# Experts' rows stored by slot and gathered onto the bias in SBUF, with casts and key loads in small packets

## The diff under test

1. Packets: the weights of the experts and of the values lie in DRAM in four parts per row, and the casts write SBUF rows in four pieces of 1024 bf16 (values and experts alike); `kvsp` has the group as its first axis, so a key load has a piece of 2048 elements for each group. The casts follow every third group, not every fourth.
2. No bias stores. The B chunks move behind the expert tiles (groups 206 to 224, and for the last four rows between the output chunks) and are copied straight into `y1`, the SBUF buffer of the sum.
3. An expert tile is stored by SyncE to its own slots (`yslots`), with no add. GpSimd then makes two gathers a row block that add from `yslots` onto `y1`: first expert, then second.
4. The loads of z and of the first four x blocks for the output stage are issued by GpSimd, those of the sum's rows are gone.
5. T and H start at group 64, O at 222.

```diff
-B_FROM, B_TO = 1, 56
-CH_FROM, CH_TO = 66, 204
-O_FROM, O_TO = 226, 316
+CH_FROM, CH_TO = 64, 204
+B_FROM, B_TO = 206, 224
+O_FROM, O_TO = 222, 316
...
-    wv_d = dt("wv", [2, 128, KI * 512], F32, kind="ExternalInput")
+    wv_d = dt("wv", [2, 4, 128, KI * 128], F32, kind="ExternalInput")
...
-    we_d = dt("we", [2 * KI, 128, NE * 512], F32, kind="ExternalInput")
+    we_d = dt("we", [2 * KI, 4, 128, NE * 128], F32, kind="ExternalInput")
...
-    kv_d = dt("kvsp", [C2, 128, NQG, 4, 512], BF16)
+    kv_d = dt("kvsp", [NQG, C2, 128, 4, 512], BF16)
...
-    y_d = dt("ysum", [SO + 128, D], F32)
+    y_d = dt("yslots", [NTILE * 128, D], F32)
...
-    chunks = [("B", rc, half) for rc in range(RCO) for half in range(2)]
-    NBIAS = len(chunks)
-    chunks.append(("T", 0, 0))
+    chunks = [("T", 0, 0)]
     for k in range(NTILE):
...
     NLAST = len(chunks)
-    chunks += [("O", rc, half) for rc in range(ROWS_IN) for half in range(2)]
+    chunks += [("B", rc, half) for rc in range(ROWS_IN) for half in range(2)]
+    NBIAS = len(chunks)
+    for rc in range(ROWS_IN):
+        chunks += [("O", rc, 0), ("O", rc, 1)]
+        if rc >= 4 and rc + 8 < RCO:
+            chunks += [("B", rc + 8, 0), ("B", rc + 8, 1)]
     NCH = len(chunks)
+    biases = [ch[1:] for ch in chunks if ch[0] == "B"]
     chunk_no = {ch: c for c, ch in enumerate(chunks)}
...
-    stage = [{"B": 0, "T": 1, "H": 1, "O": 2}[chunks[p[0]][0]]
-             for p in pieces]
-    windows = [(B_FROM, B_TO), (CH_FROM, CH_TO), (O_FROM, O_TO)]
+    stage = [(p[0] >= NLAST) + (p[0] >= NBIAS) for p in pieces]
+    windows = [(CH_FROM, CH_TO), (B_FROM, B_TO), (O_FROM, O_TO)]
...
     z_at = {n: b for b, n in z_of.items()}
-    first_y = group_of[NLAST - 1] + 4
+    first_y = group_of[NLAST - 1] + 1
...
     NZ = (NQG - 1) * C2
-    assert first_y < z_at[NZ] and group_of[NLAST] > first_y + 8
+    assert first_y < z_at[NZ] and group_of[NLAST] >= first_y
...
         silu_at.setdefault(group_of[chunk_no[("O", rc, 0)]], []).append(rc + 2)
-    silu_at.setdefault(group_of[NLAST] - 4, []).insert(0, 0)
-    silu_at.setdefault(group_of[NLAST] - 3, []).insert(0, 1)
+    for rc in range(2):
+        silu_at.setdefault(group_of[NBIAS] - 1, []).insert(rc, rc)
     silu_at.setdefault(group_of[NCH - 1] + 1, []).extend(
...
             E.dma_start(
-                out=kv[n][:, kv_base[n]:kv_base[n] + 2048 * (qg + 1)],
-                in_=kv_d[w, :, 0:qg + 1].rearrange("p g c r -> p (g c r)")
+                out=kv[n][:, kv_base[n]:kv_base[n] + 2048 * (qg + 1)]
+                .rearrange("p (g c) -> p g c", g=qg + 1),
+                in_=kv_d[0:qg + 1, w].rearrange("g p c r -> p g (c r)")
             ).then_inc(s_kv[n % C2], 16)
...
-        def bias_row(c):
-            rc, half = chunks[c][1:]
-            return yst[rc % 2][:, half * 512:(half + 1) * 512]
-
-        def store_bias(E, c):
-            rc, half = chunks[c][1:]
-            wait_chunk(E, c)
-            E.dma_start(out=y_d[rc * 128:(rc + 1) * 128,
-                                half * 512:(half + 1) * 512],
-                        in_=bias_row(c)).then_inc(s_yb[c % 4], 16)
-
-        def load_sum(E, rc):
-            if rc >= 12:
-                E.wait_ge(s_fin, rc - 11)
-            E.dma_start(out=y1[rc], in_=y_d[rc * 128:(rc + 1) * 128, :]
-                        ).then_inc(s_yg[rc // 4], 16)
+        def store_rows(E, k):
+            for half in range(2):
+                wait_chunk(E, chunk_no["H", k, half])
+            E.dma_start(out=y_d[k * 128:(k + 1) * 128, :], in_=yst[k % 2]
+                        ).then_inc(s_yo[k % 2], 16)
...
-        def wait_bias_free(E, c):
-            if c >= 4:
-                E.wait_ge(s_yb[c % 4], 16 * (c // 4))
-            elif c < 2:
+        def wait_row_free(E, k):
+            if k >= 2:
+                E.wait_ge(s_yo[k % 2], 16 * (k // 2))
+            elif k == 0:
                 E.wait_ge(s_vout[2], 16 * (RC // 2 // 3))
...
-        def wait_row_free(E, k):
-            if k >= 2:
-                E.wait_ge(s_yo, 16 * (k - 1))
-            elif k == 0:
-                for i in range(4):
-                    E.wait_ge(s_yb[i], 16 * (NBIAS // 4))
+        def wait_sum_free(E, rc):
+            if rc >= 12:
+                E.wait_ge(s_fin, rc - 11)
+            else:
+                E.wait_ge(s_mh, 2 * NTILE)
+
+        def y1_half(rc, half):
+            return y1[rc][:, half * 512:(half + 1) * 512]
...
             E.dma_start(out=xc[rc % 4], in_=x_d[rc * 128:(rc + 1) * 128, :]
-                        ).then_inc(s_xc[rc % 4], 16)
+                        ).then_inc(s_xc[rc] if rc < 4 else s_xc[4 + rc % 4],
+                                   16)
...
                 for c in sum(chunk_at[b - 1], []) if b >= 1 else []:
-                    if chunks[c][0] == "B":
-                        store_bias(E, c)
-
-                if b == first_y:
-                    E.wait_ge(s_mh, 2 * NTILE)
-                    E.wait_ge(s_yo, 16 * NTILE)
-                    for w in range(C2):
-                        load_z(E, w)
-                    for rc in range(4):
-                        load_xc(E, rc)
-                if first_y <= b < first_y + ROWS_IN:
-                    load_sum(E, b - first_y)
+                    if chunks[c][0] == "H" and chunks[c][2] == 1:
+                        store_rows(E, chunks[c][1])
                 for rc in out_at.get(b, []):
...
                         load_xc(E, rc + 4)
-                    if rc + 12 < RCO:
-                        load_sum(E, rc + 12)
-
             for rc in range(ROWS_IN, RCO):
...
             elif kind == "B":
-                E.wait_ge(s_mb, c + 1)
-                wait_bias_free(E, c)
-                E.copy(bias_row(c), p).then_inc(s_ca, 1)
+                E.wait_ge(s_mb, biases.index((k, half)) + 1)
+                wait_sum_free(E, k)
+                E.copy(y1_half(k, half), p).then_inc(s_ca, 1)
             else:
...
         def act_silu(E, rc):
-            E.wait_ge(s_yg[rc // 4], 16 * 4)
+            E.wait_ge(s_g2[rc % 4], 16 * (rc // 4 + 1))
             E.activation(y1[rc], y1[rc], AF.Silu).then_inc(s_sil, 1)
...
         def cast_block(E, j):
-            E.dma_start(out=we[j][:, :], in_=we_d[j]).then_inc(s_we, 16)
+            E.dma_start(out=we[j][:, :].rearrange("p (s c) -> p s c", s=4),
+                        in_=we_d[j].rearrange("s p c -> p s c")
+                        ).then_inc(s_we, 16)
...
-        def add_rows(E, c):
-
-            k = chunks[c][1]
-            wait_chunk(E, chunk_no["H", k, 0])
-            wait_chunk(E, c)
-            if k >= 1:
-                E.wait_ge(s_yo, 16 * k)
+        def gather_sum(E, rc, second):
+            s, i = ((s_g1, rc), (s_g2, RCO + rc))[second]
+            if second:
+                E.wait_ge(s_g1[rc % 4], 16 * (rc // 4 + 1))
             else:
-                for i in range(4):
-                    E.wait_ge(s_yb[i], 16 * (NBIAS // 4))
+                for half in range(2):
+                    wait_chunk(E, chunk_no["B", rc, half])
             E.indirect_dma_start(
-                out=y_d[:, :],
-                out_offset=bass.IndirectOffsetOnAxis(
-                    ap=sidx[:, 2 * k:2 * k + 1], axis=0),
-                in_=yst[k % 2], in_offset=None, compute_op=ALU.add
-            ).then_inc(s_yo, 16)
+                out=y1[rc], out_offset=None, in_=y_d[:, :],
+                in_offset=bass.IndirectOffsetOnAxis(
+                    ap=idx[:, i:i + 1], axis=0),
+                compute_op=ALU.add).then_inc(s[rc % 4], 16)
...
             t, x = xnr[rc % 2], xc[rc % 4]
-            E.wait_ge(s_xc[rc % 4], 16 * (rc // 4 + 1))
+            if rc < 4:
+                E.wait_ge(s_xc[rc], 16)
+            else:
+                E.wait_ge(s_xc[4 + rc % 4], 16 * (rc // 4))
             if rc >= 2:
...
                         gather_rows(E, chunks[c][1] + 2)
-                for c in sum(chunk_at[b - 1], []) if b >= 1 else []:
-                    if chunks[c][0] == "H" and chunks[c][2] == 1:
-                        add_rows(E, c)
                 if b == first_y:
...
                                 "c p o -> p c o")).then_inc(s_wo, 16)
+                    for w in range(C2):
+                        load_z(E, w)
+                    for i in range(2):
+                        E.wait_ge(s_yo[i], 16 * ((NTILE + 1 - i) // 2))
+                    for rc in range(4):
+                        gather_sum(E, rc, False)
+                    for rc in range(4):
+                        load_xc(E, rc)
+                    gather_sum(E, 0, True)
+                    gather_sum(E, 1, True)
             pool_rest(E, 0)
-            pool_rest(E, 1)
             for rc in range(ROWS_IN):
+                gather_sum(E, rc + 4, False)
+                gather_sum(E, rc + 2, True)
+                pool_rest(E, rc + 1)
                 pool_final(E, rc)
-                pool_rest(E, rc + 2)
-            for rc in range(ROWS_IN + 2, RCO):
```

(43 more changed lines are left out.)

## The computation

```python
xn = layernorm(x)
q, k = rope(rmsnorm(split(xn @ Wq.T + bq))), rope(rmsnorm(split(xn @ Wk.T + bk)))
v = split(xn @ Wv.T + bv)                       # 16 heads of 64
pattern = square(q @ k.T / 64) * causal         # no softmax
s = xn + (pattern @ v) @ Wo.T
logits = xn @ gate_w.T + gate_b                 # 8 experts, the top 2 kept
gate = softmax(top2(logits))
ffn = sum_e gate_e * (xn @ expert_w[e] + expert_b[e])
out = x + s * silu(ffn)
```

## The kernel as it stood

| what | value |
|---|---|
| median of three runs | 1198.87 us |
| the profiled execution's own time | 1203.78 us |
| its span, slowest of 8 cores | 1202.2 us (the cores: 1191.0 to 1202.2) |
| PE, DVE, ACT, POOL busy | 963.0, 706.9, 641.7, 480.3 us |
| chain that ended last, largest shares | PE 40%, DMA 28%, DVE 8%, issue 8%, SPq 6% |
| of it, adds into `ysum` (two row buffers) | 9% and 6% |
| of it, bias stores into `ysum` | 4% and 1% |
| a gather of rows on POOL (L1628), x39 | 1010 ns each |
| an add of rows on POOL (L1644), x20 and x19 | 1663 and 1590 ns each |
| cast of expert weights, issue to landing, x16 | 14.4 us (median) |
| load of a sum's row, issue to landing, x16 | 20.7 us (median) |

### Its profile

The page is one execution under the profiler, slowest core; times in us unless marked ns, Lnnn a source line. Parts: engine busy times, 40 slices in busy tenths (PEclk is TensorE's granted clock), DMA queues, the critical chain, the costliest instruction groups (busy, mean ns, idle before and its releaser), DMA issues.

```text
span 1202.2 us, 20904 instructions; the slowest of 8 cores (1191.0 to 1202.2 us)
## 1 busy us (share of the span) xinstructions
PE 963.0 (80%) x5784; PEld 350.3 (29%) x5784; DVE 706.9 (59%) x1077; ACT 641.7 (53%) x791; POOL 480.3 (40%) x368
## 2 busy tenths in 40 slices
PE   1839999999969744566999899899899717998885
PEld 1314444444434311111233233233232202222222
DVE  2547989899844624345755344444344617678884
ACT  3344654644533123345665566576666817777680
POOL 2324655645689500000032232333232106556666
PEclk9969999999999855557899899899999959999998
DMA  9964562627636999999457677676676995553322
GB/s 190 219 190 108 174 191 82 201 71 193 159 73 121 149 214 222 239 211 227 139 104 168 137 147 166 136 166 150 146 173 141 154 329 208 180 162 141 141 97 79
DMA packets 90553, 195.23 MB, mean 162 GB/s; under 512 B 15096, under 2 KB 51064, under 8 KB 85072
## 3 DMA queue, kind: packets, MB, share of 16 engines
q1 hardware_dynamic: 73504, 137.22, 38.5%
q0 software_dynamic: 16656, 55.91, 27.6%
q10 hardware_dynamic: 288, 0.79, 0.2%
HBM read 152.73 MB, written 66.40 MB: 182 GB/s over the span
## 4 chain that ended last, share of the span: by engine, by line
PE 40%; DMA 28%; DVE 8%; issue 8%; SPq 6%; ACT 5%; POOL 3%; DVEq 0%; ACTq 0%; POOLq 0%
PE ps L815 9%; DMA ysum<-s_sb,s_sidx 9%; PE ps L927 8%; PE ps L944 6%; DMA ysum<-s_early,s_sidx 6%; PE ps L861 6%; PE ps L997 5%; DMA kvsp<-s_sb 5%; DMA ysum<-s_sb 4%; PE ps L960 4%; ACT s_sb L1182 3%; DVE s_sb L1510 2%; DMA s_sb<-kvsp 2%; DVE s_we L1310 2%; DMA ysum<-s_early 1%
## 5 line engine op out<-in xcount | busy, mean ns | idle before, releaser
L1182 ACT ACTIVATE s_sb<-ps 128x1024 bf16<-128x1024 f32 (+3 forms) x442 | 394.6, 932 | 212.3 <-PE ps L927 209.7
L927 PE MATMUL ps<-s_sb 64*128 64x512 bf16 (+3 forms) x1248 | 204.5, 384 | 118.8 <-DVE s_sb L1527 41.8
L944 PE MATMUL ps<-s_sb 128*64 128x512 bf16 (+3 forms) x1248 | 192.7, 393 | 5.6 <-DVE s_sb L1512 1.9
L815 PE MATMUL ps<-s_we 128*128 128x512 bf16 x768 | 177.4, 386 | 8.0 <-DVE s_sb L1356 6.4
L997 PE MATMUL ps<-s_we,s_sb 128*128 x624 | 173.9, 391 | 3.5 <-issue 1.2
L1512 DVE TENSOR_TENSOR s_sb<-s_sb 128x1024 bf16<-128x1024 bf16 (+3 forms) x198 | 140.6, 710 | 21.0 <-DVE s_sb L1507 0.5
L927 PEld LDWEIGHTS ps<-s_sb 64*128 64x128 bf16 x1248 | 52.3, 95 | 271.4 <-issue 267.7
L1510 DVE CAST s_sb<-ps 128x1024 bf16<-128x1024 f32 x70 | 85.4, 1221 | 77.9 <-PE ps L927 77.2
L861 PE MATMUL ps<-s_we 128*128 128x512 bf16 x512 | 124.2, 400 | 6.6 <-DVE s_we L1310 6.6
L1726 POOL TENSOR_TENSOR s_sb<-s_we 128x512 bf16<-128x512 f32 x64 | 80.3, 1276 | 77.4 <-DVE s_we L1310 77.0
L1310 DVE SCALAR_TENSOR_TENSOR s_we<-ps,s_bkT,s_we 128x512 f32<-128x512 f32 x128 | 87.5, 743 | 37.0 <-ACT s_sb L1153 27.2
(11 more groups left out here) (128 smaller groups left out, 1004.1 us busy)
## 6 DMA issues: line engine op xcount, KB each, us to landing
s_we<-x SPq DMA_DIRECT2D x48, 512.0 KB, 10.7
s_we<-we POOLq DMA_DIRECT2D x16, 1024.0 KB, 14.4
s_sb<-kvsp SPq DMA_DIRECT2D x8, 2048.0 KB, 10.1
s_sb<-kvsp SPq DMA_DIRECT2D x8, 1536.0 KB, 10.5
s_we<-rope SPq DMA_DIRECT2D x8, 1024.0 KB, 10.9
kvsp<-s_sb SPq DMA_DIRECT2D x32, 256.0 KB
kvsp<-s_sb SPq DMA_DIRECT2D x16, 512.0 KB, 4.9
s_sb<-kvsp SPq DMA_DIRECT2D x8, 1024.0 KB, 15.3
```

The lines of the kernel that those rows point to most:

```text
L815: mm = E.matmul(ptri[n % 3][:, eo * 512:(eo + 1) * 512], w[c // 4][:, c % 4 * D + ki * 128: c % 4 * D + ki * 128 + 128], xnT[g % 2][:, ki ...
L927: mm = E.matmul(bank(slot[i][0] + u)[:, off:512], kv[n][64 * u:64 * u + 64, at:at + 128], qT[n % 4][64 * u:64 * u + 64, off:512], start=Tr ...
L944: mm = E.matmul(pz[64 * u:64 * u + 64, off:512], kv[n][:, at + u * 64:at + u * 64 + 64], pat[i % NPAT][:, u * 512 + off:(u + 1) * 512], st ...
L1182: E.activation(both_heads(pat[i % NPAT], off), pair(i, off), AF.Square).then_inc(s_act, 1)
```

## Measured

New time over old: 1.057, so slower.

The changed kernel takes 1268.12 us (median of four runs, 1265.08 to 1271.84), and the kernel before, run beside it, 1199.94 us. The ratio is 1.057 with an interval of 1.0534 to 1.0607: slower by about 68 us.

What follows compares the result with a forecast made beforehand. TensorE was taken as bound by waits, not its own work. 41.8 less 8, plus 24.1 less 6, less 4 gave 48 us; packets added 4, so about 52 of 1198.9, giving 1147 us (1122 to 1178).

Steps and rivals of the forecast that it cites:

- The bias stores: First attention stretch: removing bias stores and buffer waits wins 41.8 us of TensorE waits; casts take back about 8.
- The chained adds in DRAM: Expert tiles: adds into DRAM become plain stores; counted as nothing, since TensorE is already busy there.
- The key load held up behind SyncE: At 965 us, a key load issued late: removing SyncE from this wait wins 24.1 us, less 6.
- The 32 gathers: Output stage: two gathers a row on GpSimd, roughly 1 us of issue each; 4 us lost at the end.
- the strongest way to the other side: Output rows: late second gathers hold silu and TensorE; 12 rows at 5 us, 60 us, giving 1207; slower 0.06.
- The burst and the end: Loads around first output rows take back 6 us; two gathers ahead of the last row products cost 4 us.
- The small packets: Between casts: packets cut small let stores and key loads through; estimated gain 4 us.

## Review

### Why the prediction was wrong

Forecast was 1147 us, faster by 52; measured was 1268 us, slower by 68. The main cause is a wait in ScalarE's list. The silu of each output row stood there ahead of the squares of the attention, while the gather that it needs was issued by GpSimd only after its last sum (the final add) of an earlier row and landed about 10 us later. ScalarE stood still for it 137.6 us in all, TensorE waited 122.7 us for squares, and the output rows came every 23.1 us in place of 14.2. With nothing but the silu moved one row later the kernel took 1185.2 us, a ratio of 0.980 to the kernel before on the same chip in place of 1.057, and TensorE's wait for squares fell to 22.1 us; with the gathers issued two rows earlier instead it took 1180.2 and 1182.6 us, where the kernel before took 1209.0.

Step by step:

- **The bias stores.** The forecast took 41.8 us of wait away and let the casts take back 8, so 34 us. The stretch up to the expert tiles became 40.3 us shorter (184.0 to 143.7). The size was near, the make-up was not: TensorE's idle time there fell by only 12.0 us, since it now waits 32.0 us behind copies of z that wait for late stores (30.4 us) and 14.9 us for a key load, with the transfer engines at 1.00 of their time. The remaining 28.3 us are shorter busy time, from 32 bias matmuls moved to later, 16 attention matmuls that now belong to the next stretch, as the expert tiles start two groups earlier, and a granted clock of 0.69 in place of 0.56; no run parts these. With nothing but the smaller packets in the kernel before, the stretch took 189 us, so they alone did not shorten it.
- **The chained adds in DRAM.** They were counted as nothing, as TensorE was already busy there. The expert tiles took 324.7 us in place of 343.5, 18.8 us less. TensorE had waited 10.3 us there for copies of expert rows (6.9 and 3.4 us), and that wait is gone; the clock of the stretch went from 0.97 to 1.00, and it holds 16 attention matmuls more. So nothing was too little for this term. No run tried this part alone.
- **The key load held up behind SyncE.** 24.1 us of wait, less 6, were to be won. TensorE waits for no key load in the output stage any more, so that wait was rightly taken to go, but its gain can't be seen behind the loss. With the silu moved, the time from the last expert tile to the first row's last sum is 72.5 us, 2.6 less than before the change, with 24 bias matmuls moved into it.
- **The 32 gathers.** This is the step that failed. The forecast gave them roughly 1 us of issue each on GpSimd, and its sum held nothing for them but 4 us at the end: a wait at every output row was put at nothing. An issue takes 1.6 us (L1624), as an issue that adds already did before the change, but what counts is the landing, 9.4 us in the median and 10.3 in one of the rows in the middle, in a closed loop of GpSimd, the transfer, ScalarE and TensorE. The rows came 8.9 us later each, 98 us over 11; with only the silu moved, 6.4 us of each came back (16.7 us a row), and 88.9 us of the whole output stage (390.6 to 301.7). The forecast had named this chain as the strongest way to the other side, at 5 us a row, but gave slower only 0.06, and it tied the chain to the burst of loads. The rows are late without it: with the first gathers issued ahead of the burst, the slowest gather landed after 15.5 us in place of 33.0, and the rows still came every 22.9 us. The order of the lists decided it: the second gather of row rc+2 stands behind the last sum of row rc-1, and the silu of rc+2 stands at output row rc. That leaves less than one row for a landing (in that row of the middle ScalarE was ready for the silu 2.7 us after the issue), and it could be read from the code before any run.
- **The burst and the end.** The burst was priced at 6 us; the first row's last sum starts 16.3 us later after the last expert tile than before (91.4 and 75.1 us). Putting the first gathers ahead of the burst changed nothing (91.9 us, 1277.3 us in all), so it is not a matter of their order; moving the silu took it to 72.5 us, so the whole excess went with the wait in ScalarE's list, 22.1 us at the first silu and 13.4 at the third. The end was priced at 4 us and took 9.5; it stays at 45.8 us with the silu moved, but falls to 32.9 with the gathers issued two rows earlier, which points to gathers issued late there too.
- **The small packets.** Estimated at 4 us; alone on the kernel before they gave a ratio of 0.993 (0.9905 to 0.9952), about 8 us of 1209. The Trainium skill, page "DMA: Bandwidth & Descriptors", section "Queues, rings and completion order", says that each transfer engine takes turns between the queues that have work for it and drains a whole packet of one before it switches. By that rule smaller packets of the casts would let keys and stores through sooner; the measured gain agrees in sign, with 103609 packets counted in place of 90553, but no run here shows which transfer it came from.

What stays open: with the silu moved, the output stage still takes 301.7 us, where the kernel before took 266.7. Of these 35 us, 27.6 stand in the rows, which come every 16.7 us against 14.2, and 10.0 behind the last sum, while the part ahead of the first is 2.6 us shorter. The second way of cutting the loop also gives 16.7 us a row, and in both ScalarE waits for gathers only 17 us in the whole stage. So that wait is little of what is left; GpSimd's added work (193.1 us busy in place of 137.4), the copies of the moved bias tiles on VectorE and ScalarE and the lower clock (0.83 against 0.91) all stand there, and no run parts them.

### What to carry to other kernels

When work moves from one direct load to a chain (copy, gather, second gather, activation), price it by its landing, and count in the issuing list how far ahead of its use each transfer is issued: here less than one row of 14 us for a landing of 10, and one row more of room took the ratio to the kernel before from 1.057 to 0.980. A wait in the list of an engine that also feeds TensorE can be nearly as dear as one on TensorE itself (137.6 us of it on ScalarE went with 122.7 us on TensorE here), so put the operation that waits for a transfer as late as its reader allows. A wait that is taken away in a stretch with full transfer engines may come back on the next transfer there (41.8 us on bias stores went, 32.0 and 14.9 us on others came), so look at the idle time of the stretch and not at the wait's own row.

### What the runs showed of the hardware

- A gather of 128 rows of 1024 floats that adds onto SBUF took 6.2 to 33.0 us from issue to landing, 9.4 in the median, where gathers of 128 rows of 1024 bf16 that only copy, in the first two stretches, took 3.6 us in the median. No run parts the add, the size and the traffic beside them. In the burst at the start of the output stage, with the casts of Wo and the loads of z and x beside it, one of the first gathers takes 30.52 us in the chain that ended last.
- From the first row's last sum to the twelfth's, TensorE's granted clock was lower where more of the time was idle: 0.98 before (137.3 us busy of 155.8), 0.92 with the silu moved (149.8 of 183.4) and 0.81 after the change (160.2 of 253.9). So part of a wait may be paid a second time, in slower matmuls; no run holds the clock fixed to show how much. Gaps are not all of it: with the silu moved, the clock stood at its lower level of 1.2 GHz from 902 to 932 us, in the burst, where the trace, which models how long matmuls last, shows TensorE busy throughout; in the 10 us before it had been busy for 6.4. One window of it (TensorE clock 0.50, transfer engines at 1.00):

```profile
902.00:912.00 10.00, 10.00 (x37) 1.75 (x33) 7.44 (x8) 6.74 (x9) 2.79 (x5) 0.50 1.00 331
```

- The share of the transfer engines in the first stretch rose from 0.93 to 1.00 although the bias stores were gone, with the casts every third group in place of every fourth.
